# Two-layer graph network: 13 and 14 steps for TensorE in turn, two edge pieces ahead of a widening, and one step of each chunk brought by SyncE row by row

**Trace summary.** One profiled execution on the slowest core, in us unless ns is written; L12 is line 12 of the kernel. 1 busy time (PEld: TensorE's weight loads), 2 busy tenths in 40 slices (PEclk: granted clock), 3 DMA queues, 4 the chain that ended last, 5 costly groups with the idle time before them and its releaser, 6 DMA issues.

```text
span 3668.1 us, 44929 instructions
## 1 busy us (share of the span) xinstructions
PE 3163.2 (86%) x15907; PEld 2748.2 (75%) x15907; DVE 2708.6 (74%) x4897; ACT 1026.8 (28%) x590; POOL 2701.0 (74%) x2837
## 2 busy tenths in 40 slices
PE   6899999999999999991079999999999999999800
PEld 5788888888888888881068888888888888888700
DVE  6988989898988989893447676776767676766733
ACT  2222222222222222220123333333333333333200
POOL 7777777777777777765767777777777777777566
PEclk8999999999999999995589999999999999999955
DMA  3221212121121212121122323232322223231311
GB/s 97 44 65 42 65 42 65 42 65 42 42 65 42 65 42 65 42 55 43 38 57 60 100 60 99 60 99 60 96 62 71 87 59 99 60 99 42 80 38 43
DMA packets 122227, 229.16 MB, mean 62 GB/s; under 512 B 57052, under 2 KB 103441, under 8 KB 112578
## 3 DMA queue, kind: packets, MB, share of 16 engines
q0 software_dynamic: 90240, 69.48, 12.3%
q1 hardware_dynamic: 31746, 158.45, 11.9%
q10 hardware_dynamic: 190, 0.59, 0.1%
HBM read 139.23 MB, written 89.10 MB: 62 GB/s over the span
## 4 chain that ended last, share of the span: by engine, by line
PE 19%; DVE 17%; issue 8%; POOL 6%; ACT 3%; DMA 0%; DVEq 0%; POOLq 0%; ACTq 0%
PE ps_c L759 19%; DVE scan L1001 8%; POOL rows_sb L680 6%; DVE rows_sb L1025 3%; DVE rows_sb L1043 3%; ACT node_wide L547 2%; DVE gath L1084 1%; DVE ps_t L1020 1%; ACT ps_hist L569 1%; ACT ps_t L569 1%; POOL gath L611 0%; DVE mask L1034 0%; DVE gath L1050 0%; DVE spread L1224 0%; DMA rows_sb<-scan_rows,end_sb 0%
## 5 line engine op out<-in xcount | busy, mean ns | idle before, releaser
L759 PE MATMUL ps_c<-table,node_wide 128*128 128x480 f32 x14040 | 3040.5, 376 | 243.2 <-issue 159.5
L759 PEld LDWEIGHTS ps_c<-table,node_wide 128*128 128x128 f32 x14040 | 2607.4, 188 | 628.9 <-issue 165.1
L611 POOL DMA_INDIRECT gath<-x_rows,idx x1303 | 1229.8, 944 | 435.8 <-issue 395.2
L611 POOL DMA_INDIRECT gath<-c_rows,idx x1285 | 1217.8, 948 | 427.9 <-issue 390.6
L547 ACT ACTIVATE node_wide<-rows_sb 128x2560 fp32r<-128x2560 bf16 x351 | 823.2, 2346 | 2204.7 <-DVE rows_sb L1025 2204.7
L1043 DVE TENSOR_TENSOR rows_sb<-ps_c,mask 128x960 f32<-128x960 f32 x351 | 404.2, 1152 | 607.4 <-PE ps_c L759 588.4
L1001 DVE TENSOR_TENSOR_SCAN scan<-ps_t,scan,gath 128x64 f32<-128x64 f32 (+1 forms) x2496 | 610.2, 327 | 3.1 <-ACT gath L573 1.8
L1025 DVE TENSOR_TENSOR rows_sb<-ps_t,threshold 128x2560 bf16<-128x2560 int16 x351 | 523.3, 1491 | 12.2
L1050 DVE TENSOR_REDUCE gath<-rows_sb 128x96 f32<-128x960 f32 x351 | 404.7, 1153 | 12.2
L680 POOL DMA_INDIRECT rows_sb<-scan_rows,end_sb x196 | 210.8, 1076 | 62.0 <-issue 59.1
L955 DVE TENSOR_TENSOR hot_both<-ps_t,dst_lo 128x1024 bf16<-128x1024 f32 x208 | 251.8, 1211 | 1.7 <-PE ps_hist L746 1.7
(11 more groups left out here) (121 smaller groups left out, 404.1 us busy)
## 6 DMA issues: line engine op xcount, KB each, us to landing
scan_rows<-scan SPq DMA_DIRECT2D x50, 1536.0 KB
spread<-edge_attr SPq DMA_DIRECT2D x24, 1536.0 KB
srcs<-src_key SPq DMA_DIRECT2D x49, 448.0 KB, 4.3
gath<-x_rows,idx POOLq DMA_INDIRECT x1303
gath<-c_rows,idx POOLq DMA_INDIRECT x1285
rows_sb<-scan_rows,end_sb POOLq DMA_INDIRECT x196, 2.4
scan_rows<-scan SPq DMA_DIRECT2D x2, 888.0 KB
idx<-src SPq DMA_DIRECT2D x50, 32.0 KB
```

What stands on the lines that cost most here:

```text
L611: pool.indirect_dma_start(gath[:, slot, t * D:(t + 1) * D], None, table, bass.IndirectOffsetOnAxis(ap=idx[:, slot, t:t + 1], axis=0),).the ...
L759: mm = pe.matmul(made if R_OF[j] < R else acc[ring][:, g, :], node_wide[:, ring, j, g, :], table[:, part, j * W_ROW:j * W_ROW + R_OF[j] * ...
```

**Timings so far.**

| | us |
|---|---|
| median of 3 runs | 3668.69 (3667.53 to 3672.01) |
| the profiled execution's own time | 3669.95 |
| its span | 3668.1 |
| PE busy | 3163.2 (86%) |
| DVE busy | 2708.6 (74%) |
| POOL busy | 2701.0 (74%) |
| ACT busy | 1026.8 (28%) |

**Task.**

```python
def _L0_gnn_ref(h, theta_w, theta_b, phi_w, phi_b, src, dst):
    phi_all = h @ phi_w.T + phi_b
    diff = h[dst] - h[src]
    e = diff @ theta_w.T + theta_b + phi_all[src]
    out = jax.ops.segment_max(e, dst, num_segments=N_NODES)
    return jnp.where(jnp.isneginf(out), 0.0, out)

def _L1_gnn_ref(node_feat, edge_feat, src, dst, eps):
    m = jax.nn.relu(node_feat[src] + edge_feat)
    neigh = jax.ops.segment_sum(m, dst, num_segments=N_NODES)
    return (1.0 + eps[0]) * node_feat + neigh

x = _layernorm(x + _L0_gnn_ref(x, ..., src, dst))
x = _layernorm(x + _L1_gnn_ref(x, edge_attr_48, src, dst, L1_gnn_eps))
```

**Change tried.** In layer 0 the chunks of slot 1 have 13 picked steps in place of 14, the last group of them of one step alone. In the loops over the pairs of both layers (11 pairs a layer) GpSimd begins at step 1, and SyncE brings step 0: it loads the 128 starts of the rows into registers, 16 at a time, and issues 128 transfers of one 192-byte row each. The starts are made once by VectorE and stored in DRAM. So GpSimd issues 49 gathers in slot 0 and 50 in slot 1 of layer 0, and 49 in both slots of layer 1. On ScalarE the widenings of the next chunk's first two groups are no longer back to back: in layer 1 the first two edge pieces are moved between them.

```diff
+    PICKED_OF = [[PICKED, PICKED - 1], [PICKED, PICKED]]
     TAIL_PICKED = [PICKED, 8]
-    TAIL_GROUPS = [n // GROUP for n in TAIL_PICKED]
+    TAIL_GROUPS = [-(-n // GROUP) for n in TAIL_PICKED]
...
+    AT_ONCE = 16
+    ROW_BYTES = 4 * D
...
+    at_dram = nc.dram_tensor("row_starts", [MAIN, P], i32).ap()
+    row_bytes = [rows.bitcast(u8).rearrange("n b -> (n b)").unsqueeze(0) for rows in (c_dram, x1_dram)]
...
+        row_at = sb("row_at", [1, 2, P], i32)
+        at_src = hot_both[0:MAIN, 0:P].bitcast(i32)
+        at_made = hot_both[0:MAIN, P:2 * P].bitcast(i32)
...
+        def picked_steps(layer, pair, slot):
 
             j = tail_number(pair, slot)
             if j is not None:
-                return TAIL_GROUPS[j] if j < 2 else 0
-            return 0 if (layer, slot) == (0, 0) and isinstance(pair, int) and pair == 0 else GROUPS
+                return TAIL_PICKED[j] if j < 2 else 0
+            return 0 if (layer, slot) == (0, 0) and isinstance(pair, int) and pair == 0 else PICKED_OF[layer][slot]
+
+        def picked_groups(layer, pair, slot):
+
+            return -(-picked_steps(layer, pair, slot) // GROUP)
+
+        def group_size(layer, pair, slot, i):
+
+            return min(GROUP, picked_steps(layer, pair, slot) - GROUP * i)
...
+            def load_row_at(pair, slot):
+                sp.dma_start(row_at[:, slot, :], at_dram[bass.ds(pair * 2 + slot, 1), :]).then_inc(row_at_loaded, 16)
+
+            row_regs = [sp.alloc_register(f"row{k}") for k in range(AT_ONCE)]
+
+            def bring_rows(layer, slot):
+
+                for i in range(0, P, AT_ONCE):
+                    sp.load(row_regs, row_at[0:1, slot, i:i + AT_ONCE])
+                    for k in range(AT_ONCE):
+                        start = sp.snap(row_regs[k], min_val=0, max_val=(N - 1) * ROW_BYTES)
+                        sp.dma_start(gath[i + k:i + k + 1, slot, 0:D].bitcast(u8), row_bytes[layer][:, bass.ds(start, ROW_BYTES)])\
+                          .then_inc(rows_gathered[layer][slot], 16)
...
+            sp.wait_ge(starts_made, 1)
+            sp.dma_start(at_dram, at_made).then_inc(starts_stored, 16)
...
                     load_idx(0, pair, slot, pair * (2 * T) + slot * T, T)
-                    load_srcs(slot, pair * 2 + slot)
+                    load_row_at(pair, slot)
+                    load_srcs(0, pair, slot)
+                    sp.wait_ge(row_at_loaded, pair * 32 + (0 * 32 * (PAIRS - 1) + (slot - 1) * 16))
                     store(slot, pair * (2 * T) + (slot - 2) * T, T)
+                    bring_rows(0, slot)
...
                     load_idx(1, pair, slot, pair * (2 * T) + slot * T, T)
-                    load_srcs(slot, pair * 2 + slot)
+                    load_row_at(pair, slot)
+                    load_srcs(1, pair, slot)
+                    sp.wait_ge(row_at_loaded, pair * 32 + (1 * 32 * (PAIRS - 1) + (slot - 1) * 16))
                     store(slot, pair * (2 * T) + (slot - 2) * T, T)
                     load_edges(slot, pair * (2 * T) + slot * T)
+                    bring_rows(1, slot)
...
-            def widen(number, side, first=False):
+            def widen(number, ring, n, first=False):
 
                 act.wait_ge(node_hot, number + 1)
                 if not first:
                     act.wait_ge(acc_ready, number - 1)
-                act.activation(node_wide[:, side, :, :, :], hot_node[:, side, :, :, :], ACT.Copy)\
+                act.activation(node_wide[:, ring, :, 0:n, :], hot_node[:, ring, :, 0:n, :], ACT.Copy)\
                    .then_inc(widened, 1)
 
-            def widen_chunk(layer, pair, slot):
-
-                n = picked_groups(layer, pair, slot)
-                for i in range(2, n if tail_number(pair, slot) == 1 else n + 2):
-                    widen(group_number(layer, pair, slot) + i, side(layer, slot, i))
-
-            def move_edges(pair, slot, n):
+            def widen_own(layer, pair, slot):
+
+                for i in range(2, picked_groups(layer, pair, slot)):
+                    widen(group_number(layer, pair, slot) + i, side(layer, slot, i), group_size(layer, pair, slot, i))
+
+            def widen_next(layer, pair, slot, i):
+
+                if picked_groups(layer, pair, slot) and tail_number(pair, slot) != 1:
+                    n = picked_groups(layer, pair, slot)
+                    widen(group_number(layer, pair, slot) + n + i, side(layer, slot, n + i),
+                          group_size(layer, pair + slot, 1 - slot, i))
+
+            def edges_here(pair, slot):
...
+            def move_edges(pair, slot, n, q0, q1):
+
+                for q, (a, b) in list(enumerate(pieces(n)))[q0:q1]:
...
             def chunk(layer, pair, slot, t0, n):
-                if picked_groups(layer, pair, slot):
-                    widen_chunk(layer, pair, slot)
+                widen_own(layer, pair, slot)
+                widen_next(layer, pair, slot, 0)
                 if layer == 1:
-                    move_edges(pair, slot, n)
+                    edges_here(pair, slot)
+                    move_edges(pair, slot, n, 0, 2)
+                widen_next(layer, pair, slot, 1)
+                if layer == 1:
+                    move_edges(pair, slot, n, 2, None)
                     relu(pair, slot, n)
...
-                    gather(layer, 0, slot, T if (layer, slot) == (0, 0) else POOLED, first=layer == 0,
+                    gather(layer, 0, slot, T - picked_steps(layer, 0, slot), first=layer == 0,
                            t_first=FROM_X if (layer, slot) == (0, 0) else 0)
                 with pool.Fori(1, PAIRS) as pair:
                     for slot in range(2):
-                        gather(layer, pair, slot, POOLED)
+                        gather(layer, pair, slot, T - picked_steps(layer, pair, slot), t_first=1)
...
+            dve.wait_ge(at_src_loaded, 16)
+            dve.tensor_scalar(at_made, at_src, float(ROW_BYTES), None, ALU.mult).then_inc(starts_made, 1)
...
+                if not isinstance(pair, int):
+                    dve.wait_ge(rows_gathered[0][slot], pair * (16 * P))
```

More of the change, by code:

```diff
@@ L7, in gnn_resnorm @@
     fp32, bf16, i32, i16 = mybir.dt.float32, mybir.dt.bfloat16, mybir.dt.int32, mybir.dt.int16
-    fp32r = mybir.dt.float32r
+    fp32r, u8 = mybir.dt.float32r, mybir.dt.uint8
     ALU, ACT, AX = mybir.AluOpType, mybir.ActivationFunctionType, mybir.AxisListType
@@ L62, in gnn_resnorm @@
     POOLED = T - PICKED
+    PICKED_OF = [[PICKED, PICKED - 1], [PICKED, PICKED]]
     TAIL_PICKED = [PICKED, 8]
-    TAIL_GROUPS = [n // GROUP for n in TAIL_PICKED]
+    TAIL_GROUPS = [-(-n // GROUP) for n in TAIL_PICKED]
+    assert all(-(-n // GROUP) == GROUPS for of in PICKED_OF for n in of)
     KEY_ROWS = MAIN + 2
@@ L234, in gnn_resnorm @@
         edge_pad = sem("edge_pad")
+        at_src_loaded = sem("at_src_loaded")
+        starts_made = sem("starts_made")
+        starts_stored = sem("starts_stored")
+        row_at_loaded = sem("row_at_loaded")
+        rows_gathered = [[sem(f"rows_gathered{of}{s}") for s in range(2)] for of in range(2)]
         edge_moved = sem("edge_moved")
@@ L290, in rows_done @@
         def rows_done(layer, pair, slot):
-            rows_of = [POOLED, TAIL[1] - TAIL_PICKED[1]] + TAIL[2:]
+            rows_of = [TAIL[0] - TAIL_PICKED[0], TAIL[1] - TAIL_PICKED[1]] + TAIL[2:]
             all_tail = sum(rows_of[slot::2])
-            first = [T if (of, slot) == (0, 0) else POOLED for of in range(2)]
-            main = (PAIRS - 1) * POOLED
-            start = sum(first[of] + main + all_tail for of in range(layer)) + first[layer] - (0 if slot else FROM_X)
+            pooled = [T - PICKED_OF[of][slot] for of in range(2)]
+            first = [T if (of, slot) == (0, 0) else pooled[of] for of in range(2)]
+            main = [(PAIRS - 1) * (pooled[of] - 1) for of in range(2)]
+            start = sum(first[of] + main[of] + all_tail for of in range(layer)) + first[layer] - (0 if slot else FROM_X)
             j = tail_number(pair, slot)
             if j is not None:
-                return 16 * (start + main + sum(rows_of[slot:j + 1:2]))
-            return pair * (16 * POOLED) + 16 * start
-        def picked_groups(layer, pair, slot):
+                return 16 * (start + main[layer] + sum(rows_of[slot:j + 1:2]))
+            if not isinstance(pair, int):
+                return pair * (16 * (pooled[layer] - 1)) + 16 * start
+            return 16 * (start + pair * (pooled[layer] - 1))
+        def picked_steps(layer, pair, slot):
             j = tail_number(pair, slot)
             if j is not None:
-                return TAIL_GROUPS[j] if j < 2 else 0
-            return 0 if (layer, slot) == (0, 0) and isinstance(pair, int) and pair == 0 else GROUPS
+                return TAIL_PICKED[j] if j < 2 else 0
[4 more added lines that the diff above has]
+            return min(GROUP, picked_steps(layer, pair, slot) - GROUP * i)
         def group_number(layer, pair, slot):
```

(71 more changed lines are left out.)

**Outcome.** The edit cost 3.5% of the run time.

The changed kernel took 3801.03 us (3797.93 to 3803.1) beside 3670.35 us of the kernel before in the same comparison: a ratio of 1.0354, 95% interval 1.0338 to 1.0371. It is 131 us slower.

A forecast was written before the change was run, and what follows sets the result against it. TensorE and GpSimd were taken as near their limit, with all hanging on SyncE fitting its rows in a chunk. Some 37 us (layer 0) and 35 (layer 1) make 72, less a few for the start: 3600 us, 3570 to 3760.

The forecast's parts named there:

- the price of a row: SyncE's loop: about 0.40 us a row with everything, 128 rows in 51 us a chunk, inside 61.5 us.
- slow case: SyncE: 0.55 us a row with register load, 70 us plus 5 other work, chunks 75 us, 4190 us; slower 0.32.
- The way to the other side: SyncE overruns the chunk: 4190 us at 75 us a chunk, or 3830 us at 67; slower had 0.32.
- Layer 0's 37 us: Layer 0: 20 matmuls fewer save TensorE 4.3 us; a pair falls from 127.4 to about 124, 11 times 3.4.
- Layer 1's term: Layer 1: earlier edge pieces and 49 gathers cut a chunk from 63.1 to about 61.5 us, 22 times 1.6, some 35.
- VectorE's wait: Layer 1: most of VectorE's 2.76 us wait for the first edge piece, behind a 2.34 us ScalarE widening, goes.

**Why the prediction was wrong.**

The forecast was 3600 us, 72 us faster: 37 us from layer 0, where TensorE would make the rows of one step fewer in every second chunk, and 35 us from layer 1, where ScalarE would move the first edge features into PSUM earlier and GpSimd would have a gather less, provided that SyncE could bring 128 rows within a chunk. The kernel took 3801 us, 131 us slower than before.

**The main cause: SyncE's own instruction time.** The loop over the chunks came to run at SyncE's pace, 65.5 and 69.0 us in turn in layer 0 and 66.8 and 69.3 in layer 1, above the 62 to 64 us that the other engines need. When the register loads were cut from eight to one a chunk, with all 128 transfers left in, the kernel took 3643.17 us; when SyncE brought 112 of the 128 rows it took 3644.57, and with 64 rows 3645.09. So 8.6 us less of SyncE's instructions a chunk (seven loads at 1.23) take away all of the loss, and more than that brings nothing: a threshold, not a disturbance by small transfers. Chunk for chunk the excess over the kernel with 64 rows, some 3 us in layer 0 and 6 in layer 1, would add up to some 200 us in 44 chunks, and 156 were lost: SyncE had fallen behind by then, and without rows to bring it caught up at the end of each loop, where its next index load came 33 us (layer 0) and 44 us (layer 1) after the last, for 64 and 66 us with 64 rows.

**The step that failed: the price of a row.** The prediction took 0.40 us for a row with everything in, 51 us a chunk, and set that against 61.5 us. The issues alone came to 0.39 us a row (0.23 us, two register copies of 0.03 us, and gaps), inside the 0.30 to 0.53 us that the rows of before allowed. So nothing was left in the 0.40 us for what those rows did not price: 1.23 us for each load of 16 registers, 10 us a chunk. And SyncE's other work, some 5 to 8 us a chunk (four or five other issues, the wait until the rows' addresses had come, the end of the loop), stood in the prediction's slow case, at 5 us, and not in its forecast. 51 us should have been 61 for the rows and 67 to 68 in all. The way to the other side that the prediction named, 67 us a chunk and 3830 us, is what happened; it lay within the chance of 0.32 that was given to slower.

The Trainium skill ("Runtime: NRT & Kernel Launch", Instruction fetch mechanics) puts a register load at about 200 ns a register, even in bulk, and speaks of loads from HBM; by that figure, as an estimate, 128 registers would have been 26 us a chunk. Here a load of 16 from SBUF took 1.23 us, 77 ns a register: the measurement is lower, and still enough to cross the line.

**Layer 0's 37 us were wrong by themselves.** With SyncE out of the way (64 rows) a pair of chunks in layer 0 took 128.0 us on average, where the kernel before took 127.1. The prediction weighed TensorE, busy 399.56 of 400 us, against GpSimd, and left out the order in which TensorE and VectorE feed each other. TensorE multiplies groups of two steps, with small matmuls between them that count the destinations from matrices that VectorE makes. VectorE makes two of those matrices only after it has handled the product of the group before, the first 6 us after it comes and the second 8 us; a whole group (8.74 us) covers that, the halved one (4.49 us) does not. TensorE idles 1.43 and 1.36 us; then its clock is granted at 0.52, near the lower of its two levels (1.2 GHz), for 3.4 us, and the next 120 matmuls take 27.22 us for 25.72. 2.8 us of idle time and 1.5 us of slow clock give back the 4.3 us that 20 matmuls fewer had saved, and in every second pair the slow stretch is longer, 28.17 us for the 120 matmuls, so that the pair takes 128.5 us. With the row transfers undone, the kernel took 3654.69 us with 13 and 14 steps and 3645.48 us with 14 throughout: the shorter chunk cost some 9 us (11 pairs, 0.9 us each, make 10). Whether another order of VectorE's work would keep the gain was not tried.

**Layer 1's term was nearly right.** With the first edge features moved ahead of one of ScalarE's widenings, and GpSimd's 49 gathers, a chunk went from 63.2 to 61.8 us (with 64 rows), 22 times 1.4 or 31 us of the 35 forecast. VectorE's wait did not go for the most part, as forecast: 2.76 us for the first piece became 1.58 us for the third, but VectorE adds two pieces while ScalarE widens. This part alone, without rows by SyncE and with 14 steps throughout, took 3645.48 us, a ratio to the kernel before of 0.9928 (0.9911 to 0.9945). That is all the gain that the runs found in the change: the gather that a free SyncE takes off GpSimd is worth about 10 us (3654.69 us without rows, 3645.09 with 64), as much as the 13 steps lose. Rows brought to chunks that all have 14 steps were not tried.

**What to carry to other kernels.**

A queue that issues DMAs can be the bound like any engine: before work is moved to it, add up every instruction of its loop (register loads, copies, gaps, its old work, the branch) and compare the sum with the period of the loop, since a few per cent over the line make it the bound of everything. An unpriced item belongs in the sum as a range and not as zero. And a TensorE that is busy all the time does not show what it would save with less work: look, in the order of its queue, whether the engine that feeds it could feed it sooner. Here two gaps of 1.4 us cost slow clock as well.

**What the runs showed of the hardware that was not expected.**

- A register load of 16 values from SBUF took 1.23 us (median of 352; at most 4.4 us), five times an issue.
- At the end of SyncE's loop, some 800 instructions long, the next index load came 3.7 to 4.0 us behind the last row in layer 0 and 2.8 to 3.1 us in layer 1, where it comes 0.2 to 0.3 us behind it within a pair of chunks. In the round of layer 1 shown below, SyncE stood 2.40 us of that before the first instruction of the next round. So the chunk that holds the loop's end is longer by 3.5 us in layer 0 (69.0 for 65.5) and 2.5 us in layer 1. The Trainium skill ("Runtime: NRT & Kernel Launch", Instruction fetch mechanics) says that a taken branch to a place outside the fetched window forces a fetch before execution goes on; the trace agrees in that the instruction queue moved 205 packets after and 24 before, but no run shows that this fetch is the 2.40 us.

```profile
2412.52 2.40 issue
...
2415.18 0.36 SPq L387
```

- Behind a chunk's store and edge load in layer 1 the first register load took 2.2 to 3.6 us in six chunks of the trace (median of all loads 1.23), and in one of them the second and third row issue took 1.02 and 0.90 us; the median is 0.225 us.
- Two idle gaps of TensorE, 1.43 and 1.36 us long with one batch of 0.65 us between them, were followed by 3.4 us at a granted clock of 0.52; after the same gaps in the pair before, the 120 matmuls lost 2.45 us in place of 1.50.
